# A second, transposed load of x in the node stage of a two-layer graph kernel

### Which function is being tuned?

```python
# layer 0, "edge sums" and "node stage" of the kernel
agg = segment_sum(edge_attr, dst) / maximum(counts, 1)          # mean of the edges of a node
h = relu(concatenate([x, agg], -1) @ W1 + b1)                   # 256 -> 256
x = layernorm(x + h @ W2 + b2)                                  # 256 -> 128
# layer 1, "edge stage": attention over the edges of each destination
q, k, v = split(x @ qkv_w.T + qkv_b, 3, axis=1)
scores = (q[dst] * k[src]).reshape(-1, 8, 16).sum(-1) * 16 ** -0.5
w = segment_softmax(scores, dst)
x = layernorm(x + segment_sum(w * v[src], dst) @ out_w.T + out_b)
```

### Which lines change?

x is given to the kernel a second time as `x_t`, in which the 128 x 512 block of group g holds x of that group with the features on the partitions and the nodes in the order in which the transposes left them. The node stage loads that block into `xT`, which now has four slots (the space of `xT` and `aT`). ScalarE and VectorE make the high and low parts of x from `xT` in SBUF. TensorE transposes only the means, in alternation into bank 0 and bank 1. The row layout of x is still loaded, for the residual.

```diff
--- before.py
+++ after.py
@@ -51,7 +51,7 @@
 LATE = 1
 
 
-def build(nc, x, attr, dst_tile, next_tile, src_tile, dst_row, prev_row, first_dst, last_dst, w1, b1, w2, b2, qkv_wT, qkv_b, out_wT,
+def build(nc, x, x_t, attr, dst_tile, next_tile, src_tile, dst_row, prev_row, first_dst, last_dst, w1, b1, w2, b2, qkv_wT, qkv_b, out_wT,
           out_b, ident_c, head_sum_c, out):
 
     table_d = nc.dram_tensor("table_scratch", (NODES, P), F32).ap()
@@ -118,8 +118,7 @@
 
         xn = sb("xn", [P, 4, TILES, P])
         an = sb("an", [P, 4, TILES, P])
-        xT = sb("xT", [P, 2, GROUP])
-        aT = sb("aT", [P, 2, GROUP])
+        xT = sb("xT", [P, 4, GROUP])
         hT = sb("hT", [P, 2, 2, GROUP])
         x1 = sb("x1", [P, 4, TILES, P])
         o2 = sb("o2", [P, 4, TILES, P])
@@ -162,7 +161,7 @@
         src_idx = sb("src_idx", [P, 4, TILES], I32)
         out_idx = sb("out_idx", [P, 4, TILES], I32)
         xs = attr_sb
-        xsT, xdT = xT, aT
+        xsT, xdT = xT[:, 0:2, :], xT[:, 2:4, :]
         qT, keep = hT[:, 0, 0, :], hT[:, 0, 1, :]
         qk = hT[:, 1, :, :]
         vT = o2[:, 0:2, :, :].rearrange("p a j f -> p a (j f)")
@@ -364,7 +363,9 @@
 
             def node_io(g, k, _=None):
                 if inside(g, NG):
-                    wait(sp, s["n_T"], g - 3)
+                    wait(sp, s["n_lo"], g - 3)
+                    stand(sp, "gate_sp")
+                    sp.dma_start(xT[:, k, :], x_t[bass.ds(g * P, P), :]).then_inc(node_in[k], 16)
                     wait(sp, s["n_z"], g - 3)
                     stand(sp, "gate_sp")
                     sp.dma_start(xn[:, k, :, :], node_rows(x, g)).then_inc(node_in[k], 16)
@@ -529,10 +530,11 @@
 
             def node_act(g, k, _=None):
                 if inside(g, NG):
+                    act.wait_ge(node_in[k], slot_count(g, k, 48))
+                    wait(act, s["n_h"], g - 1)
+                    nc.scalar.activation(x_hi[:, k % 2, :], xT[:, k, :], ACT.Copy).then_inc(s["n_x_hi"], 1)
                     act.wait_ge(s["n_T"], g + 1)
-                    wait(act, s["n_h"], g - 1)
-                    nc.scalar.activation(x_hi[:, k % 2, :], banks[0][:, :], ACT.Copy).then_inc(s["n_x_hi"], 1)
-                    nc.scalar.activation(a_hi[:, k % 2, :], banks[1][:, :], ACT.Copy).then_inc(s["n_evac"], 1)
+                    nc.scalar.activation(a_hi[:, k % 2, :], banks[k % 2][:, :], ACT.Copy).then_inc(s["n_evac"], 1)
                 h, m = g - 4, k
                 if inside(h, NG):
                     act.wait_ge(s["n_aggr"], h + 1)
@@ -773,14 +775,14 @@
                 if inside(g, NG):
                     dve.wait_ge(s["n_x_hi"], g + 1)
                     wait(dve, s["n_h"], g - 1)
-                    V.tensor_tensor(x_lo[:, k % 2, :], banks[0][:, :], x_hi[:, k % 2, :], ALU.subtract)
+                    V.tensor_tensor(x_lo[:, k % 2, :], xT[:, k, :], x_hi[:, k % 2, :], ALU.subtract)
                 if inside(n, NG):
                     dve.wait_ge(s["n_rs"], n + 1)
                     V.scalar_tensor_tensor(nb1[:, k, :], mv1[:, k, :, 0], -1.0, rs1[:, k, :], ALU.mult, ALU.mult)\
                         .then_inc(s["n_nb"], 1)
                 if inside(g, NG):
                     dve.wait_ge(s["n_evac"], g + 1)
-                    V.tensor_tensor(a_lo[:, k % 2, :], banks[1][:, :], a_hi[:, k % 2, :], ALU.subtract)\
+                    V.tensor_tensor(a_lo[:, k % 2, :], banks[k % 2][:, :], a_hi[:, k % 2, :], ALU.subtract)\
                         .then_inc(s["n_lo"], 1)
                 if inside(n, NG):
                     for j in range(NORM1_DVE):
@@ -991,12 +993,11 @@
 
             def node_pe(g, k, _=None):
                 if inside(g, NG):
-                    pe.wait_ge(node_in[k], slot_count(g, k, 32))
-                    wait(pe, s["n_evac"], g)
-                    wait(pe, s["n_lo"], g)
-                    for src, bank in ((xn, 0), (an, 1)):
-                        for j in range(TILES):
-                            i = T.transpose(banks[bank][:, j * P:(j + 1) * P], src[:, k, j, :], ident[:, :])
+                    pe.wait_ge(node_in[k], slot_count(g, k, 48))
+                    wait(pe, s["n_evac"], g - 1)
+                    wait(pe, s["n_lo"], g - 1)
+                    for j in range(TILES):
+                        i = T.transpose(banks[k % 2][:, j * P:(j + 1) * P], an[:, k, j, :], ident[:, :])
                     i.then_inc(s["n_T"], 1)
                 h, m = g - 1, (k - 1) % 4
                 if inside(h, NG):
@@ -1100,8 +1101,11 @@
     prev_p = np.concatenate([np.full(1, -1, dst.dtype), dst_p[:-1]])
     src_p = np.concatenate([src, np.zeros(pad, src.dtype)])
     head = np.arange(P) // HD
+    x = np.asarray(x)
+    bases = np.minimum(np.arange(NG) * GROUP, NODES - GROUP)
+    x_t = np.stack([x[b:b + GROUP].reshape(P, TILES, P).transpose(2, 1, 0).reshape(P, GROUP) for b in bases])
     ins = {
-        "x": x, "attr": edge_attr_128,
+        "x": x, "x_t": x_t.reshape(NG * P, GROUP), "attr": edge_attr_128,
         "dst_tile": dst_p.reshape(ET, P).T, "next_tile": next_p.reshape(ET, P).T, "src_tile": src_p.reshape(ET, P).T,
         "first_dst": dst_p[::GROUP].reshape(1, EG), "last_dst": dst_p[GROUP - 1::GROUP].reshape(EG, 1),
         "dst_row": dst_p.reshape(P, EROW), "prev_row": prev_p.reshape(P, EROW),
```

### What did one profiled run look like?

The page is one execution under the profiler, slowest core; times in us unless marked ns, Lnnn a source line. Parts: engine busy times, 40 slices in busy tenths (PEclk is TensorE's granted clock), DMA queues, the critical chain, the costliest instruction groups (busy, mean ns, idle before and its releaser), DMA issues. The chain is left out here.

```text
span 1316.5 us, 26379 instructions
## 1 busy us (share of the span) xinstructions
PE 1081.6 (82%) x5888; PEld 788.1 (60%) x5888; DVE 1081.2 (82%) x3658; ACT 917.1 (70%) x2055; POOL 818.0 (62%) x792
## 2 busy tenths in 40 slices
PE   1787899999999999999999188877777777777762
PEld 0555688888888888888888145544444444444442
DVE  3888488998989898898989379999888878887882
ACT  0555478898988889898889455676646665666582
POOL 0677777777777741221212664777777777777776
PEclk9888899999999999999999598999989998999885
DMA  7999567767777776665655321112111212222111
GB/s 264 342 328 330 179 180 219 223 213 230 221 230 230 229 216 184 196 190 186 197 184 176 110 51 43 36 45 46 50 52 51 56 53 55 55 56 56 49 41 36
DMA packets 145073, 193.89 MB, mean 147 GB/s; under 512 B 36459, under 2 KB 70744, under 8 KB 145018
## 3 DMA queue, kind: packets, MB, share of 16 engines
q1 hardware_dynamic: 105998, 123.63, 30.7%
q0 software_dynamic: 25088, 43.70, 12.0%
q10 hardware_dynamic: 13932, 26.02, 5.6%
HBM read 97.82 MB, written 102.96 MB: 153 GB/s over the span
## 5 line engine op out<-in xcount | busy, mean ns | idle before, releaser
L417 POOL DMA_INDIRECT rows<-table_scratch,gather_i x196 | 197.2, 1006 | 250.2 <-SPq L386 192.6
L417 POOL DMA_INDIRECT attr_sb<-table_scratch,src_idx x196 | 209.3, 1068 | 78.7 <-issue 74.7
L410 POOL DMA_INDIRECT out<-an,out_idx x196 | 216.3, 1104 | 64.7 <-issue 61.3
L410 POOL DMA_INDIRECT table_scratch<-rows,scatter_i x196 | 194.4, 992 | 97.1 <-issue 50.6
L1024 PE MATMUL bank<-w_sb,hT 128*128 128x128 f32 x1568 | 201.1, 281 | 0.0
L1024 PEld LDWEIGHTS bank<-w_sb,hT 128*128 128x128 f32 x1568 | 182.4, 191 | 22.2 <-issue 22.2
L550 ACT ACTIVATE o<-o,nb,rs 128x128 f32<-128x128 f32 x392 | 160.8, 487 | 0.0
L601 ACT ACTIVATE xT<-bank 128x512 f32<-128x512 f32 x49 | 29.3, 597 | 164.5 <-PE bank L1046 164.5
L565 ACT ACTIVATE hT<-bank,b_sb 128x512 f32<-128x512 f32 x196 | 122.4, 676 | 5.4 <-PE bank L1013 5.4
L557 ACT ACTIVATE x<-x,nb,rs 128x128 f32<-128x128 f32 x294 | 123.0, 486 | 2.6 <-DVE nb L779 2.6
L534 ACT ACTIVATE x_hi<-bank 128x512 fp32r<-128x512 f32 x98 | 58.6, 598 | 69.0 <-PE bank L999 69.0
(11 more groups left out here) (157 smaller groups left out, 2868.2 us busy)
## 6 DMA issues: line engine op xcount, KB each, us to landing
table_scratch<-zeros ACTq DMA_DIRECT2D x49, 512.0 KB, 6.8
an<-table_scratch SPq DMA_DIRECT2D x98, 256.0 KB
xn<-x SPq DMA_DIRECT2D x98, 256.0 KB
table_scratch<-x SPq DMA_DIRECT2D x98, 256.0 KB
out<-o SPq DMA_DIRECT2D x98, 256.0 KB
attr_sb<-attr SPq DMA_DIRECT2D x48, 256.0 KB
reset_sb<-reset_scratch SPq DMA_DIRECT2D x49, 128.0 KB, 3.0
table_scratch<-rows,scatter_i POOLq DMA_INDIRECT x196
```

The lines of the kernel that those rows point to most:

```text
L410: pool.indirect_dma_start(out=target, out_offset=bass.IndirectOffsetOnAxis(ap=index[:, j:j + 1], axis=0), in_=source(j), in_offset=None, b ...
L417: pool.indirect_dma_start(out=target(j), out_offset=None, in_=source, in_offset=bass.IndirectOffsetOnAxis(ap=index[:, j:j + 1], axis=0), b ...
```

### How fast was the old version?

| what | value |
|---|---|
| median time | 1319.7 us |
| span of the profiled execution | 1316.5 us |
| TensorE matmul busy | 1081.6 us (82%) |
| TensorE weight loads busy | 788.1 us (60%) |
| VectorE busy | 1081.2 us (82%) |
| ScalarE busy | 917.1 us (70%) |
| GpSimd busy | 818.0 us (62%) |
| moved by DMA | 193.89 MB |
| highest DMA rate in one fortieth of the span | 342 GB/s |
| x transposes of the node stage | 392, of 128 x 128 f32, starting between 140.2 and 710.9 us |

### What did the forecast say?

The prediction took TensorE to bound the node stage, with ScalarE and VectorE nearly full. It summed 98 x 0.38 = 37 us gained, less 3 to 5 us of DMA waits, about 33 us less: 1286 us, range 1274 to 1312 us.

### Did it help?

New time over old: 0.9717, so faster.

The changed kernel took 1283.0 us, the median of 4 runs (1281.65 to 1287.8), beside 1320.9 us (1319.22 to 1322.48) for the kernel before: a ratio of 0.9717, with a 95% interval of 0.9692 to 0.9742. That is 37.9 us less. The profiled execution of the changed kernel was its slowest, 1287.8 us with a span of 1286.0 us, so its stretches are compared one by one and not by the span.

A forecast was written before the change was run, and what follows sets the result against it.

The forecast's parts named there:

- That TensorE sets the pace: Node stage: TensorE is busy all of the time at full clock, VectorE and ScalarE 90%; one group takes 5.88 us.
- The 0.44 us that four transposes cost: Node stage, TensorE's queue: removing the four x transposes per group saves 0.44 us, taking its group to 5.44 us.
- That handoffs to ScalarE and VectorE would lose 0.06 of the 0.44 us: Node stage: ScalarE and VectorE have only 0.15 us of room, so some saving is lost and a group takes 5.50 us.
- The sum of 98 times 0.38 us, or 37 us: Node stage: the gain over all 98 groups at 0.38 us each, 37 us, before waits for DMA are given back.
- The DMA share of about 0.9 early and 0.8 late: Node stage: the added 0.26 MB load per group raises the DMA share from 0.71 early and 0.60 late.
- The waits for DMA, 3 to 5 us in the early half: Early node stage: time from x's row load to its transposes shrinks from 3.9 to about 3.4 us, giving short waits.
- The strongest way to the other side: Gathers' stretch: x's row load lands over 4 us after issue, groups take 6.1 us or more, about 1330 us.

### Why was the prediction right, and where its steps were off?

**Main cause.** The kernel became 37.9 us faster because four f32 transposes per group left TensorE's queue in a stage where TensorE alone sets the pace. With only the four transposes of x left out of the kernel before, it took 1283.5 us. With the whole change made, but the four transposes of x put back beside it, it took 1320.2 us. The changed kernel took 1283.0 and the kernel before 1320.9 us. The second load, the split from SBUF and the alternating banks bring nothing measurable by themselves: the first two only make the removal possible.

**That TensorE sets the pace: right.** It was busy 100% of the stage at full clock, while VectorE and ScalarE were at 90%; afterwards it still is, but for short waits, and they are at 96 and 97%.

**The 0.44 us that four transposes cost: right.** The distance between two sets of starts in the trace was 0.44 us. From a group's first transpose to its first matmul TensorE took 0.793 us before and 0.357 us after, 0.436 us less. The whole group fell by 0.407 us, from 5.907 to 5.500 us, because the rest of it became 0.03 us longer.

**That handoffs to ScalarE and VectorE would lose 0.06 of the 0.44 us, for 5.50 us per group: the number was right by luck and the reason was wrong.** This is the step that failed. The forecast started from a group of 5.88 us, 0.03 us too short, and added 0.06 us for handoffs that are not there; the 0.03 us missing at the start and the 0.03 us just named happen to make up the same 0.06 us. TensorE didn't wait for the two engines that are nearly full. With three of the four activations of the second norm left out of the changed kernel, ScalarE fell to 79% and the group stayed at 5.500 us; with three of the four statistics of that norm left out, VectorE fell to 88% and the group stayed there as well. The 0.03 us went into TensorE's own twelve fp32r matmuls of the first product, ten spacings of which take 2.31 us instead of 2.28. It is not the extra load: from the first of the twelve to the next product it takes 2.94 us with that load and without it, and 2.91 us in the kernel before. It is not the reading of x from SBUF either: it takes 2.94 us also where x is split from PSUM. What it is stays open.

**The sum of 98 times 0.38 us, or 37 us: the term was mis-sized.** The group before was taken as 300/51 = 5.88 us, a count of instructions in a window whose edges cut a group. Measured from transposes to transposes it is 5.907 us, so the gain is 98 x 0.407 = 39.9 us. Less the 1.5 us of waits told of below, this is 38.4 us; the stage shows 39.0 us, the rest being in its first and last groups.

**The DMA share of about 0.9 early and 0.8 late: right.** It was 0.88 to 0.91 in the windows up to 500 us, and 0.80 behind that.

**The waits for DMA, 3 to 5 us in the early half: mis-sized.** The prediction took the 3.9 us between the issue of the row load of x and the transposes that wait for it to shrink to 3.4 us. It did not shrink. The median over the stage was 3.91 us before and 3.99 us after. The load is issued when VectorE's residual addition of an earlier group has freed its slot. These rows, the first of the kernel before and the others of the changed kernel, show that addition:

```profile
404.60 0.68 DVE L768 TENSOR_TENSOR x<-bank,xn 128x512 f32<-128x512 f32 x1
```

```profile
399.77 0.60 PE L1000 MATMUL bank<-ident,an 128*128 128x128 f32 x4
...
400.50 0.68 DVE L770 TENSOR_TENSOR x<-bank,xn 128x512 f32<-128x512 f32 x1
```

Before, it starts 404.60 - 403.43 = 1.17 us after the group's first transpose, which starts at 403.43 us; in the changed kernel it starts 400.50 - 399.77 = 0.73 us after it (0.66 us in the median), and so the load is issued earlier. With only the x transposes left out of the kernel before, the addition kept its place (1.14 us in the median) and the time for the load did shrink, to 3.53 us. So the 3.99 - 3.53 = 0.46 us comes from the rest of the change. The split of x from SBUF is the likely part, since ScalarE starts it 0.15 us ahead of the first transpose, against 0.64 us behind it in that kernel; no run isolates it.

In the changed kernel the groups from 300 to 500 us average 5.53 and 5.55 us instead of 5.50, with the DMA share at 0.90. That is 19 x 0.031 + 18 x 0.049 = 1.5 us in all. Without the second load, at a share of 0.78, these groups are at 5.500 us.

**The strongest way to the other side** was that this load would land over 4 us after issue in every group and make the kernel slower, at 1330 us. It didn't: waits of this kind add up to 1.5 us, though the moved data rose from 220 to 279 GB/s early in the stage. With the x transposes put back beside the whole change, the load has 4.37 us, and at a share of 0.87 TensorE was never idle.

The prediction took 37 us for the groups and gave 3 to 5 us back to waits, about 33 us; the groups brought 39.9 us and the waits took 1.5 us back, and the kernel became 37.9 us faster. The kernel before came out 1.2 us slower than the 1319.7 us from which the prediction started, so 1286 us was only 3 us above the measured 1283.0 us.

### What carries over to other kernels?

Where one engine is busy all of a stage, price a removed instruction by the distance between starts on that engine, times the groups of that stage. Ask of the others whether their busy time per group fits in the new step, here 5.3 us in 5.5. An idle time of 31 us in 300 on ScalarE that ended with a TensorE result was a consequence of TensorE's pace, not room that an earlier start could win: with x split from SBUF and the x transposes put back, the wait only moved one instruction further on and was 29 us. Transposes of data that comes from outside could be traded here for a second load: 0.26 MB per group bought 0.41 us of TensorE, at a DMA share of 0.9 and for 1.5 us of waits in all. No run shows how a higher share would do. What to check is the load with the least time from issue to use, 4.0 us here, and what frees its slot.

### What did the runs show of the hardware?

TensorE's fp32r matmuls of 512 columns start 0.228 us apart in the two kernels with eight f32 transposes per group (the kernel before, and the changed one with the x transposes put back) and 0.230 to 0.231 us apart in the five with four, at a granted clock of 1.00 in both. It costs about 0.03 us of the 0.44 per group, some 3 us of the kernel. Three explanations were tried, the added DMA traffic, the reading from SBUF and the load on ScalarE or VectorE, and none of them holds. The longer spacings stand at the same places of the group in all five.

ScalarE's copy of a 128x512 tile took 625 ns from SBUF and 598 ns from the PSUM bank, and VectorE's subtraction 699 and 692 ns. So splitting x from SBUF is no cheaper for either engine.
